# A new order of work in the engines' queues around the last head pair and the node features of a graph layer

**Profile.** How to read it: one execution, slowest core, us unless ns; L and a number is a source line. 1 busy time by engine, 2 the same in 40 slices (tenths; PEclk the granted TensorE clock), 3 DMA queues, 4 the chain that set the end, 5 groups by cost and what they waited for, 6 DMA issues and landing times. The chain is left out here.

```text
span 1269.4 us, 19486 instructions
## 1 busy us (share of the span) xinstructions
PE 1191.5 (94%) x6857; PEld 1044.4 (82%) x6857; DVE 755.0 (59%) x1241; ACT 704.9 (56%) x1069; POOL 346.8 (27%) x299
## 2 busy tenths in 40 slices
PE   6999899999999999999896997999989998999997
PEld 3555589999999999999775775999988877887884
DVE  7988815665556656656662674877764222556646
ACT  8265628777777877777764432323345332455544
POOL 1500004241423323242321110366654331211100
PEclk9999999999999999999998999999998999999999
DMA  9001130021120202020526552523344332711103
GB/s 217 10 20 30 40 84 1 1 70 40 30 70 0 70 0 70 0 70 11 175 66 191 171 192 74 175 87 96 92 135 133 88 97 66 230 33 54 30 16 98
DMA packets 72194, 99.41 MB, mean 78 GB/s; under 512 B 27241, under 2 KB 52165, under 8 KB 71631
## 3 DMA queue, kind: packets, MB, share of 16 engines
q1 hardware_dynamic: 68684, 86.11, 23.8%
q0 software_dynamic: 3456, 12.58, 3.2%
HBM read 77.04 MB, written 21.63 MB: 78 GB/s over the span
## 5 line engine op out<-in xcount | busy, mean ns | idle before, releaser
L1009 POOL TENSOR_TENSOR cos_sin_lo<-cos_sin,cos_sin_hi 125x1024 fp32r<-125x1024 f32 (+1 forms) x40 | 96.4, 2410 | 229.0 <-ACT cos_sin_hi L1125 229.0
L485 PE MATMUL p_cnt<-hot_s,hot_d 125*125 125x418 bf16 x540 | 113.2, 360 | 1.8 <-DVE hot_d L418 1.8
L416 DVE TENSOR_SCALAR hot_s<-iota_h,ends 125x1250 bf16<-125x1250 f16 x180 | 97.8, 543 | 14.6 <-PE p_cnt L485 12.5
L1480 PE MATMUL pairs_and_h<-x,mix_hi_v 128*128 128x416 f32 (+1 forms) x384 | 105.3, 356 | 0.0
L485 PEld LDWEIGHTS p_cnt<-hot_s,hot_d 125*125 125x125 bf16 x540 | 62.8, 139 | 51.5 <-DVE hot_d L418 41.1
L1480 PE MATMUL pairs_and_h<-x,mix_hi_q 128*128 128x416 f32 (+1 forms) x384 | 104.1, 352 | 0.0
L1480 PE MATMUL pairs_and_h<-x,mix_hi_k 128*128 128x416 f32 (+1 forms) x384 | 103.9, 351 | 0.0
L1584 PE MATMUL pairs_and_h<-x,xt_hi 128*125 128x512 f32 x320 | 103.0, 404 | 0.0
L737 PE MATMUL rows_in_psum<-h_hi,a_lo 125*125 125x342 f32 x300 | 96.5, 322 | 2.7 <-DVE a_lo L681 2.7
L737 PE MATMUL rows_in_psum<-h_lo,a_hi 125*125 125x342 f32 x300 | 96.6, 322 | 0.0
L737 PE MATMUL rows_in_psum<-h_hi,a_hi 125*125 125x342 f32 x300 | 96.4, 321 | 0.0
(11 more groups left out here) (301 smaller groups left out, 3098.7 us busy)
## 6 DMA issues: line engine op xcount, KB each, us to landing
x_in<-in_x_dram SPq DMA_DIRECT2D x30, 448.0 KB
attn_dram<-attn_t SPq DMA_DIRECT2D x8, 625.0 KB, 3.9
at_in<-attn_dram SPq DMA_DIRECT2D x10, 500.0 KB, 4.8
x_rows<-in_x_dram SPq DMA_DIRECT2D x10, 448.0 KB
x_in<-gnn_dram SPq DMA_DIRECT2D x10, 448.0 KB
out_dram<-rows SPq DMA_DIRECT2D x10, 448.0 KB
mix_in_v<-in_L_mix_wv_dram SPq DMA_DIRECT2D x8, 512.0 KB, 5.8
mix_in_k<-in_L_mix_wk_dram SPq DMA_DIRECT2D x8, 512.0 KB, 4.5
```

Source lines behind the costliest of these rows:

```text
L416: dve.tensor_scalar(hot_s[:, j, :], iota_h[:], ends[:, at, 0:1].rearrange("p a b -> p (a b)"), None, ALU.is_equal)
L485: last = pe.matmul(p_cnt[0:T, t % 2, n, 0:w], hot_d[:, j, 0:T], hot_s[:, j, a:a + w], start=False, stop=False)
L1009: pool.tensor_tensor(full(cs_lo, k), full(cs, k), f32(full(cs_hi, k)), ALU.subtract).then_inc(s_cslo[0], 1)
L1480: last = pe.matmul(p_w[:, n, 0:w], left[which][:, k, :], right[:, k, a:a + w], start=(k == 0 and m == 0), stop=(k == K8 - 1 and m == 2))
```

**Timings so far.**

| | before |
|---|---|
| median of 3 runs (lowest, highest) | 1273.65 us (1270.9, 1279.5) |
| the profiled execution's time | 1271.17 us |
| its span | 1269.4 us |
| PE, PEld busy | 1191.5 us (94%), 1044.4 us (82%) |
| DVE, ACT, POOL busy | 755.0, 704.9, 346.8 us |
| mean granted TensorE clock | 0.977 |

**Computes.**

```python
def _L0_gnn_ref(x, W, a, src, dst):
    h = x @ W
    a_l, a_r = (a[0, :d], a[0, d:])
    al = h @ a_l
    ar = h @ a_r
    ...
def _fourier_kernel(x, proj_mat):
    p = jnp.einsum('blhd,dm->blhm', x, proj_mat) / math.sqrt(D_HEAD)
    return jnp.concatenate([jnp.cos(p), jnp.sin(p)], axis=-1) / math.sqrt(D_KMAP)
    ...
kv = jnp.einsum('blhm,blhd->bhmd', kp, v)
attn = jnp.einsum('blhm,bhmd->blhd', qp, kv)
...
def _weight_quant(w):
    scale = 1.0 / jnp.clip(jnp.mean(jnp.abs(w)), 1e-05)
    wq = jnp.clip(jnp.round(w * scale), -1.0, 1.0) / scale
```

**Patch.** No instruction is added or dropped; queues are put in another order. GpSimd: the pair's low halves 4 go ahead of W's part 2, and pieces 2 and 3 of the feed-forward weights are issued before the ones are written. ScalarE: W's high halves 0 to 2 and the pair's step 5 go ahead of the query's third run, part 6 ahead of `keep_kv`; the magnitudes are summed as 2, 5 and 5 pieces instead of 4, 4 and 4, the last ten behind tile 3's high half. VectorE: W's low halves 0 and 1 go ahead of the query's third run, part 5 ahead of `copy_kv`, and tile i + 1's low half follows `keep_h(i - 1)`, ahead of the ternary pieces. TensorE: `query_phases(j, 5)` stands in the middle of the third query run, the total of the magnitudes in the first half of `products(5)` instead of behind `products(4)`, and the turns one step of k later.

```diff
-        MAGNITUDES_AT = {2: range(0, 4), 3: range(4, 8), 4: range(8, 12)}
+        MAGNITUDES_AT = {3: range(2, 7), 4: range(7, 12)}
-        TURNS_AT = ((0, 0), (0, 5), (1, 2))
+        TURNS_AT = ((0, 1), (0, 6), (1, 3))
@@ GpSimd
             keep_lo(LAST_PAIR, 2)
+            keep_lo(LAST_PAIR, 4)
             low_of_w(2)
-            keep_lo(LAST_PAIR, 4)
             low_of_w(4)
             keep_lo(LAST_PAIR, 6)
             low_of_w(6)
-            keep_lo(LAST_PAIR, 8)
             lows_done(pool, 6)
             load_piece(0)
             load_piece(1)
+            keep_lo(LAST_PAIR, 8)
+            for n in range(2, 4):
+                pool.wait_ge(s_mag, n - 1)
+                load_piece(n)
...
-            for n in range(2, PIECES + 2):
+            for n in range(4, PIECES + 2):
@@ ScalarE
             sines(j, 4)
+            gnn_w_high(0)
+            gnn_w_high(1)
+            keep_hi(j, 4)
+            sines(j, 5)
+            gnn_w_high(2)
             keep_run(QUERY, j, 2)
-            gnn_w_high(0)
-            keep_hi(j, 4)
-            gnn_w_high(1)
-            gnn_w_high(2)
-            sines(j, 5)
             gnn_w_high(3)
...
+            gnn_w_high(6)
             keep_kv(j)
-            gnn_w_high(6)
...
             normalise(3)
+            magnitude(0)
+            magnitude(1)
             keep_attention(j, 4)
-            for n in MAGNITUDES_AT[2]:
-                magnitude(n)
@@ VectorE
-            keep_run(QUERY, j, 2)
             phases(j, 5)
             low_of_w(0)
             low_of_w(1)
+            keep_run(QUERY, j, 2)
...
+            low_of_w(5)
             copy_kv(j)
-            low_of_w(5)
...
+            keep_xt_lo(3)
             for i in range(3, NT + 1):
-                if i < NT:
-                    keep_xt_lo(i)
+                keep_h(i - 1)
+                if i + 1 < NT:
+                    keep_xt_lo(i + 1)
...
-                keep_h(i - 1)
                 for n in TERNARY_AT.get(i, ()):
                     ternary_piece(n)
@@ TensorE
+            def total_of_magnitudes():
+                pe.wait_ge(s_mag, PIECES)
+                pe.wait_ge(s_ones, 4)
+                pe.wait_ge(s_atk, STEPS * PAIRS)
+                pe.matmul(p_tot[:, 0:PIECES], ones, mag[:], start=True, stop=True).then_inc(s_tot, 1)
...
+                        if (i, n, k) == (5, 0, half):
+                            total_of_magnitudes()
...
-            query_run(j, 2)
+            query_run(j, 2, 0, half)
+            query_phases(j, 5)
+            query_run(j, 2, half, K8)
             accumulate_kv(j, 2)
-            query_phases(j, 5)
...
-                if i == 4:
-                    pe.wait_ge(s_mag, PIECES)
-                    pe.wait_ge(s_ones, 4)
-                    pe.wait_ge(s_atk, STEPS * PAIRS)
-                    pe.matmul(p_tot[:, 0:PIECES], ones, mag[:], start=True, stop=True).then_inc(s_tot, 1)
```

**After the run.** Run time stayed within half a per cent, down by 0.41%.

The changed kernel takes 1268.02 us (median of 8 runs, 1263.9 to 1271.36) against 1273.35 us of the kernel before (8 runs): a ratio of 0.9959, 95% interval 0.9941 to 0.9976, so 5.3 us less where 11.5 were forecast. The profiled execution took 1268.67 us, its span is 1266.9 us.

The account below looks back on a forecast made before the run. TensorE was taken to bound the stretch, with waits followed by half-clock matmuls. Late part 7.5, first part 3 and middle 1 summed to 11.5 us less, 1262 us, range 1255 to 1269.

Parts of the forecast that it names:

- Late part: Tiles 5 to 9: low half ahead of ternary pieces removes 4.0 us waits, 1.6 turn, some 2 slow clock: 7.5 us.
- First part: Around the query's third run: the 5.4 us of waits for W's low half fall by about 3; counted 3 us.
- Middle: Tiles 3 to 5: regrouped sums ready tile 3, but tile 4 and transfers keep TensorE waiting; 1 of 12 us gained.
- The way in which it could have ended slower: Both five-sum blocks hold the next high half past the product, first part gives nothing: 1280 us; slower by over 1%, 0.03.

**Why the prediction was right in its late part and wrong in its sum.**

The main cause of the gain is one order on VectorE: the next tile's low half goes ahead of three ternary pieces. That order alone, on the kernel before, gave 1265.11 us beside 1274.23 (ratio 0.9927); the rest of the change without it gave 1277.33 us beside the same (ratio 1.0024). The rest nets nothing or costs a little. Below, the stretch is cut in three at ScalarE's copies of high halves: the first part runs from that of the first tile of x to that of h 1, the middle on to h 5, the late part on to h 9.

- **Late part, 7.5 us forecast: right, mechanism and size.** It was read as the waits for low halves outside the longest (4.0 us), a turn's wait (1.6 us) and half clock behind one of them (2 us). From the copy of h 5 to that of h 9 the kernel went from 61.0 to 53.5 us. The half clock was put at 2 us; from h 5 to h 6 the time fell by 4.3 us, of which the wait that went is 2.6, so 1.7 us are left for it. That the digits meet is partly luck: the same order was worth 7.7 us on the kernel before and 10.0 us with the total of the magnitudes moved.
- **First part, 3 us forecast: this step failed.** It was said that the 5.4 us of waits for W's low halves by VectorE fall by about 3. They fell by 1.8, to 3.6 us, and other waits took that back: 1.2 us more for kv and 0.6 us for its input `kv_t`, which VectorE now copies behind W's low half 5. TensorE's waits from 618 to 650 us summed to 7.7 us before and 7.8 after, and the part took 56.7 us before and 56.8 after. The forecast looked at GpSimd's later part 2 and missed part 6, moved ahead of the copies of kv: GpSimd's subtraction of it (2.37 us) lies on VectorE's two of kv, which end 0.34 us behind it and take 2.05 instead of 0.49 us. TensorE waits 2.2 us there instead of 1.0, and in both traces of the changed kernel ran at half clock behind it. With part 6 put back behind kv, the first part took 54.2 us: 2.5 us less than before were to be had, and this collision ate them. Of the 2.6 us between it and the changed kernel, 1.3 are the wait itself (three kernels with the same queues up to there and no fall of the clock took 55.5 to 55.6 us) and 1.3 the clock. This rests on one trace with part 6 put back, in which the other waits are within 0.3 us of what they were; in the timed runs it shows no gain, 1265.33 us against 1265.12 of the changed kernel timed again. The Trainium skill (SBUF — State Buffer, section "SBUF: two separate sides") says that VectorE and GpSimd share a pair of ports under an exclusive lock, which an instruction of VectorE with two inputs in SBUF also asks for against one of GpSimd that reads SBUF, and that the loser blocks for the whole instruction. The trace agrees: 0.49 us alone, 2.05 us when GpSimd's had started 0.66 us ahead.
- **Middle, 1 us forecast of 12 possible: the mechanism right, the term mis-sized.** It was said that 3 us of waiting for tile 4's x stay (measured: 3.3 us), that the transfers of the feed-forward weights hold the sums, and that these hold tile 5's high half. That high half came 1.2 us earlier against the start of the stretch (101.8 instead of 103.0 us), a wait of 3.3 us ahead of tile 5's transposes (1.2 in the second trace) was not in the sum, and two falls of the clock replaced one. From h 1 to h 5 it took 61.0 us before, 61.4 and 62.3 in two traces of the changed kernel: a loss of 0.4 to 1.4 us. With ten of the twelve loads for the sums left out it took 52.8 us, though ScalarE still made every sum: the loads set this part, and the new grouping ended the last sum only 1.2 us earlier. With the grouping, its loads and its total put back to what they were, this part took 61.3 us.
- **The sum.** 7.5 less 0.1 less 0.4 is 7.0 us in the first trace, 6.1 in the second; 5.3 and 8.2 us were timed. The time lies inside the forecast range of 1255 to 1269 us, but the gain first timed is less than half of the forecast. The 4.5 and 5.4 us between the forecast and the two traces are 3.1 us of the first part and 1.4 and 2.4 of the middle, to rounding. In the first trace 2.9 us more were lost behind the stretch, where no queue differs. The way in which it could have ended slower (15 us of waits and slow clock at both blocks of five sums) did not happen: the waits were there, but together no longer than the one they replaced (9.1 us against 10.1).

**What to carry to other kernels.**

Where an engine's queue holds both the one result that the bottleneck asks for next and work with a whole stage of slack, put the awaited result first: that order alone was the gain here. Before work is moved ahead on GpSimd, look at what VectorE does in those microseconds; and before waits for a buffer are regrouped, ask whether the transfers through it are what takes the time, since then the wait only changes its place.

**What was not expected of the hardware.**

The same wait of 2.2 us for kv was followed by a granted clock of 0.83 between 640 and 650 us in both traces of the changed kernel, and by 1.00 in three traces with the same queues up to there (VectorE's loop undone, loads left out, magnitudes as before). The first part took 56.8 us in the two and 55.5 to 55.6 in the three, so the fall of the clock is worth 1.2 us and can't be read off the length of a wait alone.

From the copy of h 9 to the end, where no queue differs, six of eight traces lie at 485.0 to 485.8 us and two at 488.0 and 489.1. In these two the granted clock between 200 and 220 us behind that copy was 0.93 and 0.92, though TensorE was busy throughout, and 1.00 in the other six; what caused it stays open. Ahead of the stretch, too, of the six traces of the changed kernel and its variants, whose queues are the same up to there, five start it between 605.0 and 607.4 us and the one with part 6 put back at 611.7. A single pair of traces can thus show more than 2 us that no edit made: two traces of the same changed kernel, 488.0 and 485.7 us, differ by that much behind the stretch.
